# Expert gates spread by repeating DMA reads, expert products as four 64 by 64 tiles in two groups

### What is the reference?

```python
x = x + _L0_conv_ref(_ln_c(x), L0_conv_W)          # scan: new = row + relu(conv1d(carry, W)), 9 taps
t = _to_tokens(x)
t = t + _L0_ffn_ref(_ln_t(t), router_w, router_b, expert_w, expert_b)
...
def _L0_ffn_ref(x, router_w, router_b, expert_w, expert_b):      # x: (8, 8192 tokens, 64), 8 experts
    router_probs = softmax(x @ router_w + router_b)
    top_p, top_i = top_k(router_probs, 2)
    top_p = top_p / sum(top_p)
    expert_out = einsum('bnd,edc->bnec', x, expert_w) + expert_b
    gathered = take_along_axis(expert_out, top_i[..., None], axis=2)
    return einsum('bnk,bnkc->bnc', top_p, gathered)
```

### What was edited?

The gates are turned to rows of f32 (`gate_c`, 128 x 128), stored in device memory (`gate_mem`), and read back once per expert into all 64 channel partitions of both position halves, 512 KB an expert, into a ring of seven tiles; entry 0 holds the eight gates as rows, for the bias. The normalised tokens go to two PSUM banks, and VectorE multiplies them by an entry of the ring in place, 1024 columns at once. TensorE makes each expert step of four 64 by 64 tiles. The bf16 parts, the doubled tokens and the spread products are gone. The expert steps stand in two groups of four in TensorE's order, and the turn of the gates stands near the start of the round.

```diff
+            def ring_entry(m, t, par):                     # sync engine's DMA queue
+                ...
+                j = ENTRIES * q + m                        # ENTRIES = 9, RING = 7
+                tile, rows = ring[j % RING], gate_mem[n].rearrange("(e f b) s -> e f (b s)", e=N_E, f=2)
+                wait(sp, s_ex, j - RING + 1)
+                for f in range(2):
+                    if m == 0:
+                        sp.dma_start(tile[C * f:C * f + N_E, :, :].rearrange("p b s -> p (b s)"), rows[:, f, :]
+                                     ).then_inc(s_ring[j % RING], 16)
+                if m:
+                    sp.dma_start(tile[:, :, :].rearrange("p b s -> p (b s)"),
+                                 rows[m - 1].unsqueeze(1).to_broadcast([2, C, PAIR_COLS])
+                                 ).then_inc(s_ring[j % RING], 16)
+
             def iteration(t, par):
+                q, n = t - L_GATE, (par - L_GATE) % 2
+                if runs(q):
+                    sp.wait_ge(s_gate_c, q + 1)
+                    wait(sp, s_ex, ENTRIES * (q - 1))
+                    sp.dma_start(gate_mem[n], gate_c[:, :]).then_inc(s_gate_mem, 16)
+                    sp.wait_ge(s_gate_mem, 16 * (q + 1))
+                for m in range(4):
+                    ring_entry(m, t, par)
+                ...                                        # load of x, moved here
                 ...                                        # stores of x3 (512 KB + 2 x 256 KB)
+                for m in range(4, 7):
+                    ring_entry(m, t, par)
                 q = t - L_LOGIT
                 if runs(q):
                     sp.wait_ge(s_hat[3], q + 1)
                     for p in range(2):
                         sp.dma_start(kept_pairs[q][:, :, p, C:ROW], hat3[:, p::2, :]).then_inc(s_kept_hat, 16)
+                for m in range(7, ENTRIES):
+                    ring_entry(m, t, par)
...
             def gates(t, par):                             # GpSimd: two products, then one sum, before: five more
...
-                gp.tensor_tensor(copies[0], for_copies(0, gate), for_copies(0, rest), ALU.add).then_inc(s_gp, 1)
-                ...
+                gp.tensor_tensor(gate_tok[:, :, :, :], by_expert(gate), by_expert(rest), ALU.add
+                                 ).then_inc(s_gate_tok, 1)
...
-            def dup_evac(hb, t, par):                      # ScalarE: four copies of 64 partitions
+            def hat1_evac(hb, t, par):
+                ...
+                nc.scalar.activation(halves(hat1_c, hb), turn_ps[hb], ACT.Copy).then_inc(s_dup_c, 1)
+
+            def hat1_to_psum(t, par):
+                ...
+                act.wait_ge(s_dup_c, 2 * (q + 1))
+                wait(act, s_z, N_E * q)
+                for hb in range(2):
+                    nc.scalar.activation(banks[:, 2 + hb, :], halves(hat1_c, hb), ACT.Copy).then_inc(s_hat1_ps, 1)
...
             def scaled(k, t, par):                         # VectorE
-                for p in range(2):
-                    ...
-                    nc.vector.tensor_tensor(z_half[(2 * k + p) % Z_BUFS][:, :], g_ps[p], halves(dup_c[n][p], k // EPAIRS),
-                                            ALU.mult).then_inc(s_z, 1)
+                j = ENTRIES * q + 1 + k
+                dve.wait_ge(s_hat1_ps, 2 * (q + 1))
+                dve.wait_ge(s_ring[j % RING], 16 * ring_loads(j))
+                z = ring[j % RING][:, :, :].rearrange("p b s -> p (b s)")
+                nc.vector.tensor_tensor(z, hat1_ps, z, ALU.mult).then_inc(s_z, 1)
...
+            def four_tiles(weights, rows, tile, **flags):  # TensorE
+                for f in range(2):
+                    for hb in range(2):
+                        last = mm(ffn_ps[f][C * hb:C * hb + C, :], weights[C * f:C * f + rows, :],
+                                  halves(tile[C * f:C * f + rows, :, :], hb), tile_position=(C * f, C * hb),
+                                  skip_group_check=True, **flags)
+                return last
...
             def expert(k, t, par):
-                ...
-                pe.wait_ge(s_z, 2 * G_STEPS * q + 2 * k + 2)
-                for p in range(2):
-                    mm(ffn_ps[hb][C * p:C * p + C, :], expert_pair_w[:, a, :], z_half[(2 * k + p) % Z_BUFS][:, :],
-                       start=False, stop=(a == EPAIRS - 1), skip_group_check=True).then_inc(s_ex, 1)
+                pe.wait_ge(s_z, N_E * q + k + 1)
+                four_tiles(expert_w2[:, k, :], C, ring[(ENTRIES * q + 1 + k) % RING], start=False, stop=(k == N_E - 1)
+                           ).then_inc(s_ex, 1)
...
             def iteration(t, par):
                 conv(0, 0, (0, 1), t, par)
+                gate_turn(t, par)
                 carry_turn(1, s_x3, t, par)
                 ...
                 conv(0, 0, (4,), t, par)
-                gate_turn(t, par)
-                ...                                        # conv, turns, gate_spread 0 to 5 and expert 0 to 3 between them
                 dup_turn(t, par)
                 conv(0, 1, (3,), t, par)
-                gate_spread(5, t, par)
+                ffn_bias(t, par)
+                for k in range(4):
+                    expert(k, t, par)
                 conv(0, 1, (4,), t, par)
                 conv(1, 1, (0,), t, par)
-                expert(4, t, par)
-                expert(5, t, par)
-                gate_spread(6, t, par)
                 route(t, par)
                 ...
                 conv(1, 1, (3, 4), t, par)
-                expert(6, t, par)
-                expert(7, t, par)
+                for k in range(4, N_E):
+                    expert(k, t, par)
                 logit(t, par)
```

More of the change, by code:

```diff
@@ L77, in build @@
         out_rows = out.rearrange("b h w c -> (b h w) c")
+        gate_mem = [nc.dram_tensor(f"gate_mem{n}", (P, P), F32, kind="Internal").ap() for n in range(2)]
         kept = nc.dram_tensor("kept_rows", (B, H, W, ROW), F32, kind="Internal").ap()
@@ L90, in build @@
         expert_rank = sb("expert_rank", [P, N_E])
[L91 to L96, removed]
+        gate_tok = sb("gate_tok", [P, N_E, 2, B])
+        gate_c = sb("gate_c", [P, P])
+        tail_ids = gate_c[:, :].rearrange("p (n b k) -> p n b k", n=2, b=B)
         gate_tile = sb("gate_rows", [P, P])
@@ L120, in build @@
         carry = [[row_tile(6 + 2 * l + n) for n in range(2)] for l in range(2)]
-        dup_c = [[pair_tile(10 + 2 * n + p) for p in range(2)] for n in range(2)]
+        hat1_c = pair_tile(10)
+        ring = [pair_tile(11 + n) for n in range(3)] + [sb(f"gates{n}", [P, B, P]) for n in range(RING - 3)]
         y_c = [row_tile(14 + l) for l in range(2)]
@@ L139, in build @@
         eps = {e: sb(f"eps{n}", [P, 1]) for n, e in enumerate((EPS_CONV, EPS_FFN))}
-        gate_c = [sb(f"gate_c{n}", [P, PAIR_COLS], BF16) for n in range(2)]
-        z_half = [sb(f"z_half{n}", [P, HALF]) for n in range(Z_BUFS)]
+        z_half = [ring[3 + n // 2][:, 4 * (n % 2):4 * (n % 2) + 4, :].rearrange("p b s -> p (b s)") for n in range(4)]
         logits = sb("logits", [P, B, CHUNK + EARLY_PARTS * K8])
@@ L206, in build @@
         conv_ps = [banks[:, n, :].rearrange("p (b j) -> p b j", b=B) for n in range(2)]
-        g_ps = [banks[:, 2 + n, :] for n in range(2)]
+        hat1_ps = banks[:, 2:4, :].rearrange("p a n -> p (a n)")
         ffn_ps = [banks[:, 4 + n, :] for n in range(2)]
@@ L251, in build @@
         s_gp = sem("s_gp")
-        s_gate_part = sem("s_gate_part")
+        s_gate_tok = sem("s_gate_tok")
         s_gate_ptr, s_gate_c = sem("s_gate_ptr"), sem("s_gate_c")
-        s_g, s_z, s_ex = sem("s_g"), sem("s_z"), sem("s_ex")
+        s_gate_mem = sem("s_gate_mem")
+        s_ring = [sem(f"s_ring{n}") for n in range(RING)]
+        s_hat1_ps = sem("s_hat1_ps")
+        s_z, s_ex = sem("s_z"), sem("s_ex")
         s_ffn_c, s_ffn_tr = sem("s_ffn_c"), sem("s_ffn_tr")
@@ L282, in wait, with ring_loads @@
                 eng.wait_ge(s, value)
+        def ring_loads(j):
+            return sum(2 if m % ENTRIES == 0 else 1 for m in range(j % RING, j + 1, RING))
         def free_again(eng, s, per_pair, q):
@@ L342, in _ @@
                                      ).then_inc(dma_sem["w_conv"], 16)
[L343 to L346, removed]
+            for f in range(2):
+                sp.dma_start(router_sb[C * f:C * f + C, N_E * f:N_E * f + N_E], router_w).then_inc(dma_sem["w_small"], 16)
+            for f in range(2):
+                sp.dma_start(expert_w2[C * f:C * f + C, :, :], expert_w.rearrange("e c n -> c e n")
+                             ).then_inc(dma_sem["w_expert"], 16)
+                sp.dma_start(bias_rows[C * f:C * f + N_E, :], expert_b).then_inc(dma_sem["w_expert"], 16)
             sp.dma_start(router_bias[:, :], router_b.rearrange("(a e) -> a e", a=1).to_broadcast([P, N_E])
@@ L354, in _ @@
             sp.dma_start(b2_rows[:, :], weight2[:, HID, :]).then_inc(dma_sem["w_gate"], 16)
-            def iteration(t, par):
```

(100 more changed lines are left out.)

80 lines of the change are left out of this document (26 added, 54 removed).

### What does the profiler show before the change?

How to read it: one execution, slowest core, us unless ns; L and a number is a source line. 1 busy time by engine, 2 the same in 40 slices (tenths; PEclk the granted TensorE clock), 3 DMA queues, 4 the chain that set the end, 5 groups by cost and what they waited for, 6 DMA issues and landing times.

```text
span 1472.0 us, 18607 instructions
## 1 busy us (share of the span) xinstructions
PE 1299.4 (88%) x5834; PEld 597.0 (41%) x5834; DVE 1178.3 (80%) x2620; ACT 584.1 (40%) x1118; POOL 686.7 (47%) x673
## 2 busy tenths in 40 slices
PE   2687999999999999999999999999999999885044
PEld 1333344444444444444444444444444444332023
DVE  2467788888888888888889988888888988762984
ACT  1333344444444444444444444444443454422210
POOL 1334454455455555455445545545554454332154
PEclk9899999999999999999999999999999999998557
DMA  1000112222221222222211122222212211114500
GB/s 50 15 18 17 29 43 54 58 58 58 58 58 47 54 58 58 58 58 58 58 46 47 40 56 58 58 58 58 51 50 58 58 44 43 43 45 103 116 24 15
DMA packets 208768, 74.90 MB, mean 51 GB/s; under 512 B 138493, under 2 KB 208189, under 8 KB 208669
## 3 DMA queue, kind: packets, MB, share of 16 engines
q1 hardware_dynamic: 207389, 72.10, 19.8%
q0 software_dynamic: 1024, 1.57, 0.3%
q10 hardware_dynamic: 256, 0.03, 0.0%
HBM read 22.84 MB, written 50.86 MB: 50 GB/s over the span
## 4 chain that ended last, share of the span: by engine, by line
PE 29%; issue 28%; POOL 27%; DVE 12%; ACT 3%; SPq 1%; POOLq 0%; DMA 0%; DVEq 0%; ACTq 0%
PE banks L1142 11%; PE banks L1239 8%; POOL hat_tiles L429 7%; PE banks L1116 4%; POOL hat_tiles L421 4%; POOL hat L421 4%; POOL hat L429 4%; DVE z_half L776 3%; PE banks L1228 3%; POOL gate_part L452 2%; ACT pair_tiles L559 2%; POOL gate_part L458 2%; POOL gate_part L461 1%; POOL ln_mean L413 1%; POOL rl L454 1%
## 5 line engine op out<-in xcount | busy, mean ns | idle before, releaser
L1142 PE MATMUL banks<-pair_tiles,conv_w 128*128 128x512 f32 x1260 | 618.2, 599 | 9.4 <-DVE pair_tiles L763 8.0
L776 DVE TENSOR_TENSOR z_half<-banks,pair_tiles 128x512 f32<-128x512 f32 x512 | 328.1, 683 | 80.4 <-PE banks L1228 80.2
L1142 PEld LDWEIGHTS banks<-pair_tiles,conv_w 128*128 128x128 f32 x1260 | 219.2, 192 | 184.6 <-issue 146.8
L1239 PE MATMUL banks<-z_half,expert_pair_w 128*64 128x512 f32 x1024 | 251.3, 610 | 2.1 <-DVE z_half L776 2.1
L429 POOL TENSOR_TENSOR hat<-hat,ln_rstd 128x1024 f32<-128x1024 f32 x64 | 121.7, 1902 | 213.2 <-DVE ln_rstd L744 213.2
L413 POOL TENSOR_TENSOR ln_mean<-ln_sum,one_over_c 128x16 f32<-128x16 f32 x128 | 28.3, 221 | 341.0 <-DVE ln_sum L723 341.0
L731 DVE TENSOR_REDUCE ln_var<-square 128x16 f32<-128x1024 f32 x128 | 155.2, 1213 | 19.4 <-ACT square L532 19.2
L1228 PE MATMUL banks<-gate_c,spread 128*128 128x512 bf16 x512 | 158.1, 386 | 11.5 <-DVE z_half L776 11.2
L559 ACT ACTIVATE pair_tiles<-banks 64x512 f32<-64x512 f32 x256 | 151.5, 592 | 23.4 <-PE banks L1116 14.8
L429 POOL TENSOR_TENSOR hat_tiles<-hat_tiles,ln_rstd 128x1024 f32<-128x1024 f32 x64 | 121.6, 1901 | 12.1 <-DVE ln_rstd L744 12.1
L537 ACT ACTIVATE ln_dev<-ln_var,eps 128x16 f32<-128x16 f32 x128 | 39.4, 308 | 216.2 <-DVE ln_var L731 215.4
(11 more groups left out here) (186 smaller groups left out, 1516.6 us busy)
## 6 DMA issues: line engine op xcount, KB each, us to landing
pair_tiles<-in_x SPq DMA_DIRECT2D x32, 512.0 KB, 5.1
out_x<-x_t SPq DMA_DIRECT2D x32, 512.0 KB, 3.3
kept_rows<-x_t SPq DMA_DIRECT2D x64, 256.0 KB, 4.8
kept_rows<-hat SPq DMA_DIRECT2D x64, 256.0 KB, 3.5
pair_tiles<-in_L_ffn_weight SPq DMA_DIRECT2D x1, 2080.0 KB
conv_w<-in_L_conv_W SPq DMA_DIRECT2D x4, 80.0 KB, 2.4
bias_rest<-in_L_ffn_expert_b ACTq DMA_DIRECT2D x16, 2.0 KB
conv_w<-in_L_conv_W SPq DMA_DIRECT2D x4, 64.0 KB, 2.5
```

Source lines behind the costliest of these rows:

```text
L776: nc.vector.tensor_tensor(z_half[(2 * k + p) % Z_BUFS][:, :], g_ps[p], halves(dup_c[n][p], k // EPAIRS), ALU.mult).then_inc(s_z, 1)
L1142: last = mm(conv_ps[l][:, :, lo:hi], conv_w[l][:, tap, :], src[:, :, lo + d:hi + d], start=(i == 0), stop=(i == len(SHIFTS) - 1))
L1239: mm(ffn_ps[hb][C * p:C * p + C, :], expert_pair_w[:, a, :], z_half[(2 * k + p) % Z_BUFS][:, :], start=False, stop=(a == EPAIRS - 1), skip ...
```

### How long did it take before?

| | before |
|---|---|
| median of 3 runs | 1473.86 us (1473.46 to 1476.65) |
| the profiled execution, its time | 1473.69 us |
| the profiled execution, its span | 1472.0 us |
| TensorE busy | 1299.4 us, 88% |
| VectorE busy | 1178.3 us, 80% |
| GpSimd busy | 686.7 us, 47% |
| ScalarE busy | 584.1 us, 40% |
| DMA: bytes, mean rate | 74.90 MB, 51 GB/s |
| mean granted TensorE clock | 0.953 of full speed |

### Faster or slower?

Change in run time: +147.8%.

The kernel takes 3655.13 us (3654.1 to 3658.49, four runs) against 1475.26 us before (1473.46 to 1476.82, four runs): 2.478 times the time, 95% interval 2.474 to 2.482. The prediction was 1441 us.

What follows compares the result with a forecast made beforehand. TensorE set the pace before; afterwards neither TensorE's (34 us) nor VectorE's floor would be met. VectorE's 33.5 us plus waits of 2.5, 1.5 and 1.5 gave 39.1 us rounds, saving 33 us over 29.8 rounds: 1441 us, range 1370 to 1545.

Steps and rivals of the forecast that it cites:

- about 2 us more for the entry: Between the rstd of hat3 and expert 6's product: time for the entry's load, after 1.9 us scaling and a 3.5 us store.
- the 2.5 us that were forecast: VectorE waiting per round because the entries of experts 6 and 7 stand behind the store of hat3 in the queue.
- The way to the other side that the prediction named: Entries 3 to 5 also late, VectorE waits 6 us more, 42 us rounds, about 1528 us; chance of slower 0.37.
- 8.8 had been forecast: Expert products on TensorE: nine steps take 8.8 us if four 64 by 64 tiles overlap like two 128 by 64.
- The 1024-column products: VectorE's products with the gates: sixteen of 0.68 us become eight of about 1.22 us, 1.1 us less a round.
- 33.5 in the forecast: VectorE's work a round after the change, about 33.5 us, down from 34.6 us.
- from 39.1 to 34: TensorE's work a round: spread products (4.9 us) go, bias and turns save about 1 us, leaving about 34 us.
- 40.2 us: Length of a round before the change, from 5074 TensorE records at 170 a round, 29.8 rounds.
- the forecast's sum: Round after the change: 33.5 + 2.5 + 1.5 + 1.5 for old waits, about 39.1 us.
- 1.5 us a round for two things together: TensorE meets the gate turn before the chosen gates are ready, and gates travel through memory: 1 to 2 us.

### Why was the prediction wrong?

**The main cause.** The change reads each 512 KB of gates with one DMA whose source has the two position halves as its slowest dimension, and such a DMA ran on two of the sixteen engines: while only those loads moved, the DMA share was 0.12 to 0.13 at 49 to 52 GB/s. An entry takes 10 us or more, a round needs eight, and the round grew from 39.0 to 107.9 us. With the 64 repetitions as the slowest dimension, in two DMAs of 256 KB, the share rose to 0.92 to 0.95 and the time fell from 3655.1 to 1804.6 us with the bytes unchanged; also in two DMAs, but with 4 as the slowest dimension, the share was 0.26 and the time 2570.3 us; distinct rows in place of repeated ones, in the shape of the change, left it at 3678.4 us (one run each of these two). In the packet records, at the times when none but 4 KB packets were in flight, there were exactly two of them for 2284 of 2417 us, four for 1140 of 1316 us, and with 64 first sixteen or more for 364 of 498 us. The Trainium skill, "DMA: Bandwidth & Descriptors", section "Why a DMA increments its semaphore by 16 and not by 1", says that the engine count is the largest one up to 16 that divides the slowest non-1 dimension of both sides; by that rule the three forms get 2, 4 and 16 engines, and the measured shares agree.

**The step that failed: "about 2 us more for the entry".** The prediction gave the load of one 512 KB entry this term and no source for it, next to a 3.5 us landing of 256 KB stores, and did not ask how the new DMA is shaped. It measured 10 to 12 us from one entry to the next. The prediction also charged it once a round, as latency behind the store of hat3, where all eight entries stood end to end; VectorE waited 2172 us for them, 68 us a round in place of the 2.5 us that were forecast. The way to the other side that the prediction named, the entries of experts 3 to 5 late and 6 us more of waiting a round, named the right kind of wait, for three of the eight entries and at a tenth of the size.

**Idle VectorE and slow clock are consequences.** TensorE was busy 40% of the span; in 1840 to 1860 us it did nothing and its granted clock was 0.50, the lower of its two levels (1.2 GHz), against 1.00 in the steady part before. Conv matmuls lengthened from 599 to 760 ns on average. This is no second cause: with the 64 repetitions first, and in the runs built on that form, the mean clock is 0.87 to 0.92 again.

**What held.** The spread products went, and four 64 by 64 tiles overlap as well as two 128 by 64 tiles did. In a run that loads 64 bytes a partition for each entry in place of 4096 and multiplies by a constant tile of the same size, with the order of the work kept (the kernel with small entries), the 256 expert steps cost 142.7 + 107.8 = 250.5 us of TensorE, 0.98 us a step, as forecast, and with 35.7 us for the 32 bias steps it is 8.9 us a round, where 8.8 had been forecast. The 1024-column products take 1.22 us, as forecast, and VectorE's work is 33.7 us a round in the same kernel, 33.5 in the forecast, 34.2 before.

**TensorE's work fell less than forecast.** The forecast took 5 us a round off it, from 39.1 to 34; between 300 and 1200 us it was busy 787.7 of 900 us with small entries and 893.5 before, which is about 37 us of a 42.2 us round and 39 us of a 39.2 us one. One part of what is missing, 1.1 us a round, is the convolutions, whose busy time rose from 618.2 to 654.4 us. The round of the kernel before was also counted too long, 40.2 us for one of 39.0 to 39.4; with the right round, and its work scaled along, the forecast's sum gives 38 us and the same gain of about 33 us, so this is not what failed.

**The second error: the order was not free.** The forecast gave 1.5 us a round for two things together: that TensorE, in its fixed order, meets the gate turn at the start of a round, and that the gates make a trip through memory. With small entries, the traffic almost taken away, the kernel still took 1568.0 us, 94 us over the one before, where the prediction expected a gain of 33 us with the traffic. In that kernel the router's first step and the next round's sum of x3 on VectorE lie 11.2 us apart (median of 26 rounds), before 8.2; the round is 42.2 us, before 39.2. Both grew by 3.0 us. VectorE waited 99.1 us before these sums, 11.9 us in the kernel before. Between the two now stand, in a chain, the second group of expert steps (3.6 us), the gate logits, the reads of the expert sums on ScalarE and the gates. Moving a convolution ahead of the first group of expert steps removed 80 us of VectorE's waits for it and only 7 us of time, which fits a chain that sets the round and does not pass that convolution. So the busy time that TensorE no longer needs was not turned into time of the kernel. The chain itself was read from the trace; no run shortened it.

**How the 2180 us divide, taken off in this order.** 1850.6 us go with the shape of the entries' DMAs. 210.0 us go to the last two entries standing behind the wait for hat3 and its store: issued ahead of it, they bring 1804.6 us down to 1594.6 us. Of the other 119 us, 94 is what the kernel with small entries keeps; but that one still has the two entries behind the store and waits 52 us for small entries, so the split of these 119 us between volume and order is not settled. In another order the parts come out otherwise: with the two entries left where they were, taking the volume away brought 237 us. That and the 210 us add up to more than the 330 us that the kernel with 64 repetitions first is above the one before, so the two overlap; both at once was not tried. How much of the order's share is the second group and how much the place of the gate turn was not tried.

### What carries over to other kernels?

Before a large DMA goes into a loop, look at its slowest dimension on both sides: a broadcast over two halves ran on two engines here, and the same bytes, cut so that 64 stood first, took half the kernel's time away. In the profile, read the DMA share while only that DMA moves: 0.12 means two engines of sixteen, however low the mean share of the page looks. And where engines run in a fixed order, busy time taken from the fullest one counts only if the round's chain gets shorter; price the chain, not the sum.

### What did the runs show of the hardware?

- The other transfers of the queue wait behind loads that use two engines: the load of x landed after 26.4 us in place of 5.1, and its issue alone took 9.95 us, against 0.59 us with 64 repetitions as the slowest dimension of the entries.
- On two engines, reading one 4 KB row 64 times over is no slower than reading 64 rows: 3655.1 against 3678.4 us (the second in one run).
- Eight times the engines gave four times the rate: 49 to 52 GB/s on two, 94 on four, 191 to 210 on sixteen, the last with stores among the entries. The median 4 KB packet took 162 ns in the first two kernels and 282 ns in the third. Repeated rows and 64 partitions a DMA were the same on four and on sixteen, so they alone do not explain it; the cause is open.
- 4 MB a round on sixteen engines, issued ahead of the store of hat3, left the kernel at 1594.6 us, 27 us above the one that loads 64 bytes a partition behind that store.
- The four 64 by 64 tiles of f32, 512 columns each, took 0.98 us a step of four products, as long as a step of two 128 by 64 tiles before.
